# Second attention of a two-layer tower: attend in three fp16 passes, three tiles behind the scores

## The chip, the cores and the metric

The kernel runs on one core of one Trainium2 chip. The metric is the device time of one execution, in microseconds (us).

## What is computed

A batch of 16 sequences of 1024 tokens passes through an embedding with a width-9 window, an attention with softmax, a mixture of experts, a second attention and a second mixture of experts. The change lies in the second attention (`_L1_attn_ref`), which has no softmax: its weights are the squared positive part of the scores.

```python
norm = jnp.linalg.norm(x, axis=-1, keepdims=True) * jax.lax.rsqrt(jnp.float32(d))
xn = x / jnp.maximum(norm, EPS) * g
uv = jax.nn.silu(jnp.einsum('bnd,de->bne', xn, W_uv) + b_uv)
u, v, base = uv[..., :H], uv[..., H:2 * H], uv[..., 2 * H:]
q = base * gamma[0] + beta[0]
k = base * gamma[1] + beta[1]
qk = jnp.einsum('bns,bms->bnm', q, k) * jax.lax.rsqrt(jnp.float32(S))
attn = jnp.square(jax.nn.relu(qk))
gated = u * jnp.einsum('bnm,bmh->bnh', attn, v)
return jnp.einsum('bnh,hd->bnd', gated, W_o) + b_o
```

x is the layer-normed token vector of 64 values; 128 is the width of u, v, q and k. The result is added to h, and each batch's mean and variance are measured for the next layer norm.

## The kernel before

One batch is one sequence: 1024 tokens in 8 tiles of 128. `emit_attention1` (L1295) runs the five engines through the same order of batches, given by `turns` (L1342): a body without a batch (`b is None`) that only prepares batch 0, batch 0, a hardware loop of seven turns with two batches each, and batch 15. A body walks over the tiles m = 0 to 7. Each engine executes its own list in the order written, and engines meet only in semaphores (`Signal`, L47).

For tile m of batch b, in this order:

- TensorE, `scores` (L1387): six fp16 matmuls of 512 columns into the score buffer `sps[m % 2]`: q and k are each held as a high and a low fp16 part, and three products are added (high-high, high-low, low-high) for each half of the 1024 columns.
- VectorE (L1505): relu and scale from `sps` to `a_sb[m % 2]`, fp32.
- ScalarE (L1548): squares `a_sb` in place.
- TensorE, `attend` (L1397): adds v (tile m, 128x128) times `a_sb` into `ops`, in fp32, one tile behind the scores: in the order written, attend(m-1) follows scores(m).

After tile 7's attend VectorE multiplies `ops` by u (`gate_output`, L1480, at tile 0 of the next batch), TensorE projects it with W_o in fp32 (`project`, L1433, at tile 1), and VectorE adds the bias and then h (`add_projection`, L1484), takes the mean (`measure_mean`, L1490), GpSimd subtracts it (L1368), ScalarE squares (L1540) and VectorE sums (`measure_variance`, L1496).

Beside this the operands of the next batch are made, through one more PSUM buffer `pps`, which semaphore `p_free` hands from one user to the next (`operand`, L1409, at tiles 2 to 5):

- xT: GpSimd stages the normed x in three products and a copy, fp32, twice side by side (L1355 to L1365); TensorE transposes it (8 transposes, fp32); ScalarE copies it to fp16 `xs` (L1555); VectorE writes the low half of `xs` (L1514).
- base: four matmuls, Silu by ScalarE (L1557); then VectorE makes q and k in fp32 (`full`) and in fp16 (`high`) (L1520, L1522), and GpSimd the fp16 low parts (`low`, L1373).
- u: four matmuls, Silu (L1561). v: 24 matmuls of 128 columns, Silu to fp32 (L1564).

## Time and profile before

| what | value |
|---|---|
| time, median of 3 runs | 2966.23 us (2960.78 to 2969.25) |
| time of the profiled execution | 2966.41 us |
| its span | 2964.6 us |
| granted TensorE clock, mean | 0.954 |
| TensorE matmul busy | 2634.0 us, 89% |
| VectorE busy | 2137.4 us, 72% |
| ScalarE busy | 1961.9 us, 66% |
| GpSimd busy | 1164.9 us, 39% |

The second attention lies between about 2256 and 2773 us of the span. In that stretch no weights or activations are moved by DMA. Busy shares over the whole span mix five stages with different limits, so they say little on this one: its own rows stand below. A row of the timeline gives the start and the length of an instruction, both in us; instructions with one line and shape in a row are merged (xN), and square brackets give the idle time of the engine before it and who ended it.

### The profile page before, as it was taken

How to read it: one execution, taken by the hardware profiler on the slowest of the kernel's cores; microseconds unless marked ns; L12 is line 12 of the kernel's file. 1: busy time of each engine (PE TensorE's matmuls, PEld its weight loads, DVE VectorE, ACT ScalarE, POOL GpSimd, SP SyncE). 2: the span in 40 equal slices, each digit the busy share in tenths (PEclk: the TensorE clock that was granted, in tenths of full speed). 3: DMA queues.
4: the chain of work that ended last, by engine and by line, in shares of the span. 5: the costliest groups of instructions: out<-in, count | busy, mean ns of one | idle time of the engine just before them, and what ended most of it. 6: DMA issues, size and time to landing. Idle time of an engine off the chain costs nothing. (4 is left out here: it accounts for less than half of the span.)

```text
span 2964.6 us, 49800 instructions
## 1 busy us (share of the span) xinstructions
PE 2634.0 (89%) x18966; PEld 1031.0 (35%) x18966; DVE 2137.4 (72%) x3009; ACT 1961.9 (66%) x2875; POOL 1164.9 (39%) x1078
## 2 busy tenths in 40 slices
PE   6883999999999999999999759999996999999375
PEld 3441233222332322233222234444443454544221
DVE  3443898999888998989899855555554555555578
ACT  2322999999999999999999635555553444344153
POOL 5552433333443432343333134554543323222276
PEclk9996999999999999999999979999997999999687
DMA  7661211111211111121111012122120000000011
GB/s 198 173 176 29 49 34 47 42 40 38 50 41 36 44 48 31 47 50 33 45 42 42 9 42 75 58 82 62 62 83 1 1 0 0 0 0 0 1 57 57
DMA packets 87378, 142.61 MB, mean 48 GB/s; under 512 B 28563, under 2 KB 30869, under 8 KB 87317
## 3 DMA queue, kind: packets, MB, share of 16 engines
q1 hardware_dynamic: 75540, 99.84, 12.7%
q0 software_dynamic: 11776, 41.97, 4.9%
q8 instruction: 37, 0.61, 0.1%
q14 instruction: 25, 0.20, 0.0%
HBM read 78.29 MB, written 4.72 MB: 28 GB/s over the span
## 5 line engine op out<-in xcount | busy, mean ns | idle before, releaser
L754 DVE TENSOR_REDUCE nmax<-ring 128x1 f32<-128x1024 f32 x1024 | 1191.1, 1210 | 125.3 <-PE ring L680 122.3
L802 ACT ACTIVATE exps<-ring,nmax 128x1024 f32<-128x1024 f32 x1024 | 1140.0, 1114 | 112.2 <-DVE nmax L754 110.6
L680 PE MATMUL ring<-k_stack,q_stack 96*128 96x512 f16 x2048 | 624.5, 387 | 57.4 <-ACT exps L802 28.1
L694 PE MATMUL outT<-exps,vz 128*32 128x256 f32 x8192 | 640.7, 391 | 0.9 <-DVE gated L766 0.5
L836 POOL TENSOR_TENSOR vz<-v,rz 128x128 f32<-128x128 f32 x257 | 102.9, 401 | 893.2 <-DVE rz L761 829.7
L1091 ACT ACTIVATE hid<-hps,b 128x1024 f32<-128x1024 f32 x256 | 284.9, 1113 | 199.3 <-PE hps L1032 197.9
L1548 ACT ACTIVATE a<-a 128x1024 f32<-128x1024 f32 x128 | 135.3, 1057 | 271.1 <-DVE a L1505 271.1
L694 PEld LDWEIGHTS outT<-exps,vz 128*32 128x32 f32 x8192 | 169.1, 108 | 418.6 <-issue 392.9
L680 PEld LDWEIGHTS ring<-k_stack,q_stack 96*128 96x128 f16 x2048 | 122.7, 98 | 469.5 <-ACT exps L802 330.1
L1042 PE MATMUL yps<-hid,w 128*64 128x512 f32 x1024 | 266.9, 600 | 1.1 <-ACT hid L1091 1.1
L1505 DVE TENSOR_SCALAR a<-sps 128x1024 f32<-128x1024 f32 x128 | 156.6, 1224 | 126.5 <-PE sps L1393 125.0
L1404 PE MATMUL ops<-a,v 128*128 128x512 f32 x512 | 243.8, 598 | 2.3 <-ACT a L1548 1.1
L1148 POOL TENSOR_TENSOR acc<-acc,term 128x512 f32<-128x512 f32 x112 | 142.8, 1275 | 242.1 <-DVE term L1275 241.1
L1032 PE MATMUL hps<-xs,w1h 128*64 128x512 f16 x1024 | 198.2, 381 | 1.0 <-issue 0.9
L802 ACT ACTIVATION_READ_ACCUMULATOR exps<-ring,nmax 128x1 f32 x1024 | 198.1, 194 | 0.0
L1032 PE MATMUL hps<-xs,w1l 128*64 128x512 f16 x1024 | 198.1, 380 | 0.0
L1275 DVE SCALAR_TENSOR_TENSOR term<-yps,b,wb 128x512 f32<-128x512 f32 x112 | 84.0, 750 | 131.0 <-PE yps L1042 113.5
L251 POOL DMA_INDIRECT win<-in_table,idx x128 | 121.8, 952 | 88.9 <-PE psT L269 63.7
L376 DVE COPY winT<-psT 128x640 f32<-128x640 f32 x64 | 52.7, 823 | 127.3 <-PE psT L269 127.1
L848 POOL TENSOR_TENSOR split_lo<-split_in,split_hi 128x1024 f16<-128x1024 f32 x64 | 136.5, 2134 | 11.4 <-POOL split_hi L842 11.4
L269 PE MATMUL psT<-ident,win 128*128 128x128 f32 x640 | 93.3, 287 | 53.5 <-DVE winT L376 26.8
L1404 PEld LDWEIGHTS ops<-a,v 128*128 128x128 f32 x512 | 93.5, 190 | 94.7 <-issue 69.2
(264 smaller groups left out, 3512.9 us busy)
## 6 DMA issues: line engine op xcount, KB each, us to landing
wb<-m_spread SPq DMA_DIRECT2D x256, 128.0 KB, 3.0
q_stack<-split_hi SPq DMA_DIRECT2D x256, 64.0 KB, 2.0
k_stack<-split_hi SPq DMA_DIRECT2D x256, 64.0 KB, 2.0
q_stack<-split_lo SPq DMA_DIRECT2D x128, 64.0 KB, 2.0
k_stack<-split_lo SPq DMA_DIRECT2D x128, 64.0 KB, 2.0
out_h<-h SPq DMA_DIRECT2D x16, 256.0 KB, 2.0
win<-in_table,idx POOLq DMA_INDIRECT x128, 3.9
n_stack<-split_hi SPq DMA_DIRECT2D x16, 128.0 KB, 2.3
```

What stands on the lines that cost most here:

```text
L680: last = nc.tensor.matmul(tile[:, j * HALF:(j + 1) * HALF], q_st[e.group][:, e.head, e.tile * P:(e.tile + 1) * P], k_st[e.group][:, e.head ...
L694: last = nc.tensor.matmul(outT[h * DH:(h + 1) * DH, quarter], vz[:, e.n % EG, h * DH:(h + 1) * DH], e_sb[:, e.n % EG, h, quarter], start=f ...
L754: nc.vector.tensor_reduce(nmax[:, e.head:e.head + 1], ring[e.slot][:, :], axis=AX.X, op=ALU.max, negate=True).then_inc(max_done.sem, 1)
L802: nc.scalar.activation(e_sb[:, k, e.head, :], tile[:, :], ACT.Exp, bias=nmax[:, e.head:e.head + 1], scale=1.0, accum_out=zsum[:, k, e.head ...
L848: nc.gpsimd.tensor_tensor(lo[i][:, :], split_in[i][:, :], hi[i][:, :], ALU.subtract).then_inc(split_done.sem, 1)
L1032: last = nc.tensor.matmul(hps[ht % 2][half, cols], w1[:, ht, half], xs[par][:, cols], start=(n == 0), stop=(n == 1), skip_group_check=True)
L1042: last = nc.tensor.matmul(yps[expert % 2][half * D:(half + 1) * D, :], w2_sb[:, ht, :], hid[ht % 2][:, half * HALF:(half + 1) * HALF], sta ...
L1091: nc.scalar.activation(hid[ht % 2][:, :], hps[ht % 2][:, :], ACT.Gelu, bias=b1_sb[:, ht:ht + 1], scale=1.0 / WS).then_inc(gelu_done.sem, 1)
L1148: step(nc.gpsimd.tensor_tensor(acc[:, :], acc[:, :], term[e % 2][:, :], ALU.add))
L1404: last = nc.tensor.matmul(ops_[:, cols], v_sb[par][:, m * P:(m + 1) * P], a_sb[m % 2][:, cols], start=(m == 0), stop=(m == TILES - 1), ski ...
L1505: nc.vector.tensor_scalar(a_sb[m % 2][:, :], sps[m % 2][:, :], 0.0, S1 ** -0.5, ALU.max, ALU.mult).then_inc(relu_done.sem, 1)
L1548: nc.scalar.activation(a_sb[m % 2][:, :], a_sb[m % 2][:, :], ACT.Square).then_inc(a_ready.sem, 1)
```

## The change

- Attend is done like the scores: the weights are held as fp16 high part `a_h` and low part `a_l`, v as `v_hl`, and three fp16 products per half are added (high-high, v's low part with `a_h`, v's high part with `a_l`).
- The chain of a tile becomes: relu by VectorE to `a_r`; square to fp32 `a_f` by ScalarE; high part `a_h` by ScalarE (a second square with fp16 result) for even tiles and by GpSimd (a copy with fp16 result, `high_part`) for odd ones; low part `a_l` by VectorE (`low_part`, a_f minus a_h). The three are rings of four buffers, and attend runs three tiles behind the scores (`AHEAD`), into the next batch for tiles 5 to 7. VectorE's low part of tile m-2 stands ahead of the relu of tile m.
- The scores wait for a new semaphore `s_free`, given by ScalarE as it begins the tile two before.
- The normed x is staged by GpSimd as fp16 high and low part (`stage_part`), one batch earlier, spread over tiles 0 to 5, and transposed by fp16 matmuls with an identity; VectorE's low half of `xs` is gone.
- The operands of the next batch are made at tiles 0 (xT), 1 (base), 4 (u) and 5 (v). q and k in both precisions are made by ScalarE (`split_part`, tiles 2 and 3), not VectorE. ScalarE makes v twice, GpSimd its low part (`split_values`, tile 6).
- Gating moves to tile 2, projection to tile 3, mean to tile 4, centring to tile 5, its square to tile 6, variance to tile 7. The projection frees `pps` after its first addition.
- The values of weights are halved and W_o doubled (`VALUE_SCALE`). The hardware loop has six turns, and two batches more stand outside of it. In the embedding two semaphores are reset at the end.

```diff
+AHEAD = 3
+RINGA = 4
+VALUE_SCALE = 2.0
...
@@ -1343,37 +1359,75 @@
             body(None, 1, False, True)
             body(0, 0, False, True)
-            with eng.Fori(0, (NB - 2) // 2) as i:
+            with eng.Fori(0, (NB - 4) // 2) as i:
                 body(i * 2 + 1, 1, True, True, settle=False)
                 body(i * 2 + 2, 0, True, True)
-            body(NB - 1, 1, True, False)
+            body(NB - 3, 1, True, True, settle=False)
+            body(NB - 2, 0, True, True, stage=False)
+            body(NB - 1, 1, True, False, stage=False)
         @block.gpsimd
         def _(pool):
             xn_free.open(pool)
...
+            def step(ins):
+                ins.then_inc(pool_done.sem, 1)
+                pool.wait_ge(pool_done.sem, pool_done.take())
+            def stage_part(b, n):
+                x, xh, xl = x_f[:, :, :], xn[:, :, 0:D], xn[:, :, D:2 * D]
+                if n < 3:
+                    src, stat, op = ((batch(h_sb, b), mean, ALU.subtract), (x, r1, ALU.mult), (x, r2, ALU.mult))[n]
+                    step(nc.gpsimd.tensor_tensor(x, src, wide(batch(stat, b), D), op))
+                elif n == 3:
                     pool.wait_ge(xn_free.sem, xn_free.take())
+                    step(nc.gpsimd.tensor_copy(xh, x))
+                else:
+                    step(nc.gpsimd.tensor_tensor(xl, x, xh, ALU.subtract))
+                    pool.sem_inc(xn_ready.sem, 1)
+            def high_part(m):
+                pool.wait_ge(af_done.sem, af_done.take())
+                nc.gpsimd.tensor_copy(a_h[m % RINGA][:, :], a_f[m % RINGA][:, :]).then_inc(ah_done[1].sem, 1)
+            def split_low(i, par):
+                pool.wait_ge(split.sem, split.take())
+                nc.gpsimd.tensor_tensor(low[i][1 - par][:, :], full[i][:, :], high[i][1 - par][:, :],
+                                        ALU.subtract).then_inc(qk_ready.sem, 1)
+            def split_values(par):
+                pool.wait_ge(v_split.sem, v_split.take())
+                nc.gpsimd.tensor_tensor(v_hl[1 - par][1][:, :], v_f[:, :], v_hl[1 - par][0][:, :],
+                                        ALU.subtract).then_inc(v_ready.sem, 1)
+            def centre(at):
+                pool.wait_ge(mean_done.sem, mean_done.take())
+                nc.gpsimd.tensor_tensor(centred[:, :, :], batch(h_sb, at), wide(batch(mean, at), D),
+                                        ALU.subtract).then_inc(centred_done.sem, 1)
+            for n in range(5):
+                stage_part(0, n)
+            def body(b, par, has_prev, has_next, settle=True, stage=True):
+                ahead = 1 if b is None else b + 2
+                for m in range(TILES):
+                    if b is not None and m % 2:
+                        high_part(m)
+                    if stage and m <= 2:
+                        stage_part(ahead, m)
+                    if m in (3, 4) and has_next:
+                        split_low(m - 3, par)
+                    if m == 5 and has_prev:
+                        centre(b - 1)
+                    if m == 5 and stage:
+                        stage_part(ahead, 3)
+                        stage_part(ahead, 4)
+                    if m == 6 and has_next:
+                        split_values(par)
+                if b is not None and not has_next:
+                    centre(b)
                 if settle:
+                    for q in (xn_free, pool_done, split, v_split, mean_done, af_done):
                         q.settle(pool)
             turns(pool, body)
...
             def scores(par, m):
                 if m == 0:
                     pe.wait_ge(qk_ready.sem, qk_ready.take(2))
+                pe.wait_ge(s_free.sem, s_free.take())
...
                 if m == 0:
                     pe.wait_ge(gated_done.sem, gated_done.take())
-                    pe.wait_ge(p_free.sem, p_free.taken + 1)
+                    pe.wait_ge(v_ready.sem, v_ready.take())
+                vh, vl = (v[:, m * P:(m + 1) * P] for v in v_hl[par])
                 for j in range(2):
                     cols = slice(j * HALF, (j + 1) * HALF)
-                    last = nc.tensor.matmul(ops_[:, cols], v_sb[par][:, m * P:(m + 1) * P], a_sb[m % 2][:, cols],
-                                            start=(m == 0), stop=(m == TILES - 1), skip_group_check=True)
+                    for n, (v, a) in enumerate(((vh, a_h), (vl, a_h), (vh, a_l))):
+                        last = nc.tensor.matmul(ops_[:, cols], v, a[m % RINGA][:, cols], start=(m == 0 and n == 0),
+                                                stop=(m == TILES - 1 and n == 2), skip_group_check=True)
                 if m == TILES - 1:
                     last.then_inc(o_done.sem, 1)
...
-                        last = nc.tensor.transpose(pps[:, t * P:(t + 1) * P], xn[:, t, :], ident[:, :])
+                        last = nc.tensor.matmul(pps[:, t * P:(t + 1) * P], xn[:, t, :], ident_h[:, :], start=True,
+                                                stop=True)
...
-            def body(b, par, has_prev, has_next, settle=True):
+            def body(b, par, has_prev, has_next, settle=True, stage=True):
                 for m in range(TILES):
                     if b is not None:
                         scores(par, m)
-                        if m:
-                            attend(par, m - 1)
+                        if m >= AHEAD:
+                            attend(par, m - AHEAD)
                         elif has_prev:
-                            attend(1 - par, TILES - 1)
-                    if m == 1 and has_prev:
+                            attend(1 - par, TILES + m - AHEAD)
+                    if m == 3 and has_prev:
                         project()
-                    if has_next and 2 <= m <= 5:
-                        operand(("xT", "base", "u", "v")[m - 2])
+                    if has_next and m in (0, 1, 4, 5):
+                        operand({0: "xT", 1: "base", 4: "u", 5: "v"}[m])
                 if b is not None and not has_next:
-                    attend(par, TILES - 1)
+                    for m in range(TILES - AHEAD, TILES):
+                        attend(par, m)
                     pe.wait_ge(gated_done.sem, gated_done.take())
                     project()
                 if settle:
...
+            def low_part(m):
+                r, high_done = m % RINGA, ah_done[m % 2]
+                dve.wait_ge(high_done.sem, high_done.take())
+                nc.vector.tensor_tensor(a_l[r][:, :], a_f[r][:, :], a_h[r][:, :], ALU.subtract).then_inc(a_ready.sem, 1)
             def gate_output(par):
                 dve.wait_ge(o_done.sem, o_done.take())
                 nc.vector.tensor_tensor(gated[:, :], ops_[:, :], u_sb[par][:, :], ALU.mult).then_inc(gated_done.sem, 1)
             def add_projection(b):
                 dve.wait_ge(proj_done.sem, proj_done.take())
-                link(nc.vector.tensor_tensor(proj[:, :, :], pps[:, 0:HALF].rearrange("p (t d) -> p t d", d=D),
-                                             shared(bo_sb[:, :], TILES), ALU.add))
-                nc.vector.tensor_tensor(batch(h_sb, b), batch(h_sb, b), proj[:, :, :], ALU.add).then_inc(p_free.sem, 1)
+                nc.vector.tensor_tensor(proj[:, :, :], pps[:, 0:HALF].rearrange("p (t d) -> p t d", d=D),
+                                        shared(bo_sb[:, :], TILES), ALU.add).then_inc(p_free.sem, 1)
+                link(dve.drain())
+                nc.vector.tensor_tensor(batch(h_sb, b), batch(h_sb, b), proj[:, :, :], ALU.add)
             def measure_mean(b):
-                dve.drain()
+                link(dve.drain())
                 link(nc.vector.reduce_sum(batch(mean, b), batch(h_sb, b), AX.X))
                 nc.vector.tensor_scalar(batch(mean, b), batch(mean, b), 1.0 / D, None, ALU.mult).then_inc(mean_done.sem, 1)
...
-            def body(b, par, has_prev, has_next, settle=True):
+            def body(b, par, has_prev, has_next, settle=True, stage=True):
                 for m in range(TILES):
                     if b is not None:
+                        if m >= 2 or has_prev:
+                            low_part((m - 2) % TILES)
                         dve.wait_ge(s_done.sem, s_done.take())
-                        nc.vector.tensor_scalar(a_sb[m % 2][:, :], sps[m % 2][:, :], 0.0, S1 ** -0.5, ALU.max,
-                                                ALU.mult).then_inc(relu_done.sem, 1)
-                    if m == 0 and has_prev:
+                        nc.vector.tensor_scalar(a_r[m % 2][:, :], sps[m % 2][:, :], 0.0,
+                                                (S1 * VALUE_SCALE) ** -0.5, ALU.max, ALU.mult).then_inc(relu_done.sem, 1)
+                    if m == 2 and has_prev:
                         gate_output(1 - par)
-                    if m == 1 and has_prev:
+                    if m == 3 and has_prev:
                         add_projection(b - 1)
+                    if m == 4 and has_prev:
                         measure_mean(b - 1)
-                    if m == 2 and has_next:
-                        dve.wait_ge(xs_high.sem, xs_high.take())
-                        nc.vector.tensor_tensor(xs[LOWER, :], pps[LOWER, :], xs[LOWER, :],
-                                                ALU.subtract).then_inc(p_free.sem, 1)
-                    if m in (4, 5) and has_next:
-                        i = m - 4
-                        if i == 0:
-                            dve.wait_ge(base_done.sem, base_done.take())
-                        nc.vector.tensor_scalar(full[i][:, :], base[:, :], gb[:, i:i + 1], gb[:, i + 2:i + 3],
-                                                ALU.mult, ALU.add)
-                        nc.vector.tensor_scalar(high[i][1 - par][:, :], base[:, :], gb[:, i:i + 1],
-                                                gb[:, i + 2:i + 3], ALU.mult, ALU.add).then_inc(split.sem, 1)
-                    if m == 6 and has_prev:
+                    if m == 7 and has_prev:
                         measure_variance(b - 1)
                 if b is not None and not has_next:
+                    low_part(TILES - 2)
+                    low_part(TILES - 1)
                     gate_output(par)
                     add_projection(b)
                     measure_mean(b)
                     measure_variance(b)
                 if settle:
...
+            def split_part(i, out):
+                return nc.scalar.activation(out, base[:, :], ACT.Identity, bias=gb[:, i + 2:i + 3],
+                                            scale=gb[:, i:i + 1])
+            def body(b, par, has_prev, has_next, settle=True, stage=True):
+                nxt = 1 - par
                 for m in range(TILES):
                     if b is not None:
                         act.wait_ge(relu_done.sem, relu_done.take())
-                        nc.scalar.activation(a_sb[m % 2][:, :], a_sb[m % 2][:, :],
-                                             ACT.Square).then_inc(a_ready.sem, 1)
-                    if m == 4 and has_prev:
+                        act.sem_inc(s_free.sem, 1)
+                        if m % 2 == 0:
+                            nc.scalar.activation(a_h[m % RINGA][:, :], a_r[0][:, :], ACT.Square)
+                        nc.scalar.activation(a_f[m % RINGA][:, :], a_r[m % 2][:, :],
+                                             ACT.Square).then_inc(af_done.sem if m % 2 else ah_done[0].sem, 1)
+                    if m == 6 and has_prev:
                         square()
-                    if has_next and 2 <= m <= 5:
+                    if not has_next:
+                        continue
+                    if m in (0, 1, 4, 5):
                         act.wait_ge(p_done.sem, p_done.take())
-                        if m == 2:
-                            nc.scalar.activation(xs[:, :], pps[:, :], ACT.Copy).then_inc(xs_high.sem, 1)
-                        elif m == 3:
-                            nc.scalar.activation(base[:, :], pps[:, :], ACT.Silu, bias=w.bb[:, :],
-                                                 scale=1.0 / WS).then_inc(p_free.sem, 1)
+                    if m == 0:
+                        nc.scalar.activation(xs[:, :], pps[:, :], ACT.Copy).then_inc(p_free.sem, 1)
+                    elif m == 1:
+                        nc.scalar.activation(base[:, :], pps[:, :], ACT.Silu, bias=w.bb[:, :],
+                                             scale=1.0 / WS).then_inc(p_free.sem, 1)
+                    elif m in (2, 3):
+                        i = m - 2
+                        if i == 0:
                             act.drain().then_inc(base_done.sem, 1)
-                        elif m == 4:
-                            nc.scalar.activation(u_sb[1 - par][:, :], pps[:, :], ACT.Silu, bias=w.bu[:, :],
-                                                 scale=1.0 / WS).then_inc(p_free.sem, 1)
-                        else:
-                            nc.scalar.activation(v_sb[1 - par][:, :], pps[:, :], ACT.Silu,
-                                                 scale=1.0 / WS).then_inc(p_free.sem, 1)
+                            act.wait_ge(base_done.sem, base_done.take())
+                        split_part(i, high[i][nxt][:, :])
+                        split_part(i, full[i][:, :]).then_inc(split.sem, 1)
+                    elif m == 4:
+                        nc.scalar.activation(u_sb[nxt][:, :], pps[:, :], ACT.Silu, bias=w.bu[:, :],
+                                             scale=1.0 / WS).then_inc(p_free.sem, 1)
+                    elif m == 5:
+                        nc.scalar.activation(v_hl[nxt][0][:, :], pps[:, :], ACT.Silu, scale=1.0 / WS)
+                        nc.scalar.activation(v_f[:, :], pps[:, :], ACT.Silu, scale=1.0 / WS).then_inc(p_free.sem, 1)
+                        act.drain().then_inc(v_split.sem, 1)
```

## Rows read from the trace of the kernel before

**Rows 1.** Busy us by stretch: start:end, length; PE, PEld, DVE, ACT, POOL (count); clock, DMA.

```profile
2307.00:2368.00 61.00, 60.46 (x273) 30.36 (x272) 35.44 (x39) 26.05 (x26) 18.01 (x14) 1.00 0.00 1
2732.00:2775.00 43.00, 33.53 (x127) 16.22 (x125) 20.07 (x25) 13.10 (x14) 2.09 (x2) 0.93 0.00 0
```

**Rows 2.** Timeline of VectorE: the first and the last of 15 steady gatings (start, length).

```profile
2307.99 1.23 DVE L1482 TENSOR_TENSOR a_gated<-ops,u 128x1024 f32<-128x1024 f32 x1 [0.49 <-PE ops L1404]
...
2738.27 1.23 DVE L1482 TENSOR_TENSOR a_gated<-ops,u 128x1024 f32<-128x1024 f32 x1 [0.49 <-PE ops L1404]
```

**Rows 3.** Timeline of TensorE: a tile's scores and attend; project.

```profile
2578.38 0.38 PE L1393 MATMUL sps<-a_qh,a_kh 128*128 128x512 f16 x1
...
2579.67 1.88 PE L1404 MATMUL ops<-a,v 128*128 128x512 f32 x4
2581.39 0.38 PE L1393 MATMUL sps<-a_qh,a_kh 128*128 128x512 f16 x1
...
2741.39 1.89 PE L1436 MATMUL pps<-wo,a_gated 128*128 128x64 f32 x16
2743.12 0.38 PE L1393 MATMUL sps<-a_qh,a_kh 128*128 128x512 f16 x1
```

**Rows 4.** VectorE: timeline (projection; relu and variance), then its groups by line.

```profile
2313.03 0.69 DVE L1486 TENSOR_TENSOR a_proj<-pps,bo 128x512 f32<-128x512 f32 x1 [2.53 <-PE pps L1436]
2313.89 0.69 DVE L1488 TENSOR_TENSOR h<-h,a_proj 128x512 f32 x1 [0.17 <-DVE a_proj L1486]
...
2757.33 1.23 DVE L1505 TENSOR_SCALAR a<-sps 128x1024 f32<-128x1024 f32 x1 [1.79 <-PE sps L1393]
2758.47 0.68 DVE L1499 TENSOR_REDUCE stats<-a_centred 128x8 f32<-128x512 f32 x1
...
L1230 DVE TENSOR_TENSOR w1l<-w1s,w1h 128x2048 f16<-128x2048 f32 x1 | 2.3, 2293 | 0.0
```

**Rows 5.** Timeline of ScalarE: a square with the operation behind it, twice.

```profile
2316.82 1.06 ACT L1548 ACTIVATE a<-a 128x1024 f32<-128x1024 f32 x1 [5.23 <-DVE a L1505]
2317.79 1.01 ACT L1555 ACTIVATE a_xs<-pps 128x1024 f16<-128x1024 f32 x1
...
2567.22 1.06 ACT L1548 ACTIVATE a<-a 128x1024 f32<-128x1024 f32 x1 [2.55 <-DVE a L1505]
2568.18 1.10 ACT L1557 ACTIVATE base<-pps,buv_base 128x1024 f32<-128x1024 f32 x1
```

**Rows 6.** GpSimd's groups by line (line, shapes, count, busy us, mean ns).

```profile
L842 POOL TENSOR_TENSOR split_hi<-split_in,one 128x1024 f16<-128x1024 f32 x64 | 121.3, 1895 | 6.1 <-ACTq L813 6.1
...
L1373 POOL TENSOR_TENSOR a_kl<-a_k,a_kh 128x1024 f16<-128x1024 f32 x16 | 34.1, 2128 | 28.8 <-DVE a_kh L1522 28.8
L1362 POOL TENSOR_TENSOR xn<-xn,stats 128x512 f32<-128x512 f32 x32 | 33.4, 1044 | 5.5 <-POOL xn L1362 5.2
...
L1365 POOL COPY xn<-xn 128x512 f32<-128x512 f32 x16 | 9.8, 612 | 1.0
```

**Rows 7.** Timeline outside the stage: VectorE and GpSimd side by side; VectorE's group.

```profile
2864.66 1.95 DVE L1961 TENSOR_TENSOR m_z<-m_z,m_beta 128x512 f32<-128x512 f32 x1
2864.77 1.27 POOL L1833 TENSOR_TENSOR m_base<-y_all,m_b2s 128x512 f32<-128x512 f32 x1
...
2778.58 4.49 DVE L1673 TENSOR_TENSOR y_all<-h,stats 128x2048 f32<-128x2048 f32 x2 [0.53 <-PEq L406]
2780.96 9.17 POOL L1625 TENSOR_TENSOR y_all<-y_all,stats 128x2048 f32<-128x2048 f32 x2 [2.10 <-DVE y_all L1673]
...
2792.51 3.62 POOL L1625 TENSOR_TENSOR y_all<-y_all,stats 128x2048 f32<-128x2048 f32 x1 [2.38 <-DVE y_all L1673]
...
L1961 DVE TENSOR_TENSOR m_z<-m_z,m_beta 128x512 f32<-128x512 f32 x16 | 25.2, 1577 | 0.5
```

**Rows 8.** Timeline of VectorE: the last batch's last relu and gating.

```profile
2760.34 1.23 DVE L1505 TENSOR_SCALAR a<-sps 128x1024 f32<-128x1024 f32 x1 [1.20 <-PE sps L1393]
2764.73 1.22 DVE L1482 TENSOR_TENSOR a_gated<-ops,u 128x1024 f32<-128x1024 f32 x1 [3.17 <-PE ops L1404]
```

53 lines of the change are left out of this document (23 added, 30 removed).

## The prediction

> **What bounds the kernel now.** I read the page first: the stage of the change is about a sixth of the span, where TensorE's digit is 9. Then the busy time by stretches of that stage [rows 1]: in a steady stretch of 61 us TensorE is busy 60.46, VectorE 35.44, ScalarE 26.05, GpSimd 18.01, at a granted clock of 1.00 (2.4 GHz). TensorE is the bound and the other three have room. One batch takes (2738.27 - 2307.99) / 14 = 30.73 us, from one gating to the one 14 batches later [rows 2]. Then the order of time on TensorE [rows 3]: six score matmuls from 2578.38 to 2579.67, 1.29 us or 0.215 each; the fp32 attend, two matmuls recorded as four, to 2581.39, 1.72 us; project, 16 records, from 2741.39 to 2743.12, 1.73 us. A matmul of 128 columns is put at a quarter of 0.215, 0.054.
>
> **TensorE after the change.** Attend becomes six fp16 matmuls of the scores' shape: 1.29 us, so 0.43 less per tile and 3.4 per batch. Per batch: 16 x 1.29 (scores and attends) + 1.73 (project, still fp32) + 8 x 0.054 (xT, fp16 now) + 2 x 0.86 (base, u: four matmuls of 0.215 each) + 24 x 0.054 (v) = 25.8 us. If TensorE stayed the bound, 4.9 us a batch would go. What was gained must now be held by the others, whose sums are:
>
> VectorE. The relu stays (1.23, next SBUF-sourced operation 1.14 after its start [rows 4]). Added: eight low parts, fp32 minus fp16 to fp16. The same form over 2048 elements takes 2.293 [rows 4] against 0.69 for 512 in fp32 (the residual add, same rows), so 1024 cost 2.293 - 1024 x (2.293 - 0.69) / 1536 = 1.22. Gone: the low half of xs and four affine splits. Sum: 8 x (1.14 + 1.14, its successor also starting early) + gating 1.25 [rows 2] + projection add, link and residual add 1.55 [rows 4] + mean 1.05 (a reduction, a link, a short operation) + variance 0.7 = 22.8 us, waits excluded.
>
> ScalarE. Squares start 0.97 apart from the next operation [rows 5]. 12 squares (8 fp32 results, 4 high parts) 11.6, xs 1.0, base, u 2.1, four splits about 1.0 each (unseen; between the copy's 1.01 and base's 1.10, with a bias, and their successor starts early), v twice 2.0, square of centred 0.6 (half the width): 21.3 us. It fits.
>
> GpSimd [rows 6]. Three staging steps 1.04 each, copy 0.61, xl 1.04, two low parts and v's low part 2.13 each, centre 1.04 (staging's shape): 12.2 us. Four high parts by copy, fp32 to fp16, 1024 wide, are unseen. Below: more than the fp32 copy of half the width, 0.61; above: the multiply that makes an fp16 high part of this size, 1.90. I take 1.1, a little under twice 0.61, since the nearest row is a copy and an fp16 result costs nothing extra elsewhere (2.13 for 1024 against 1.04 for 512 in fp32). Sum 16.6 us.
>
> **The port.** The new low parts are VectorE operations with two inputs in SBUF, and that has a price here [rows 7]: the operation at 2864.66, 512 wide, takes 1.95 where the same shape takes 0.69 [rows 4]; GpSimd's addition of 1.27 began 0.11 later and was not stretched; 0.69 + 1.27 = 1.96. The other way round, two GpSimd products beginning at 2780.96 take 9.17 where each alone takes 3.62: 1.9 too much, about what was left of the VectorE pair that ended at 2783.07. So such operations exclude each other for their whole length, either can lose, and the loser pays the other's rest. Before the change the only such VectorE operation of a batch is the residual add, beside no GpSimd work. After it, GpSimd's 16.6 and VectorE's 8 x 1.22 + 0.69 = 10.5 share one thing: 27.1 us a batch, the largest sum of all.
>
> The Trainium skill states this in "SBUF — State Buffer", section "Who interferes with whom": a VectorE instruction with two SBUF inputs contends with a GpSimd instruction that reads SBUF, and the second fully blocks. By that rule the change pays with waiting what it saves in columns; the trace agrees (1.95 for 0.69), also in that it was not always the one recorded second that lost.
>
> **Walk through a batch.** Times from the start of the low part of tile 6 (slot 0). A slot on VectorE is: low part of tile m-2, relu of m, extras. relu(0) ends at 2.4. ScalarE then does two squares and xs: 3.0 us, to 5.4. TensorE's base stands behind xs and ahead of scores(2): 0.86, then scores to relu 1.5 (1.29 plus the last matmul's end and a semaphore): relu(2) starts at 7.8, whether or not the port was free, so the collisions of slots 0 to 2 are covered. Attend(7), gating to 10.35, low(1), relu(3) to 12.6. Attend(0) waits for the gating, project behind it: 10.4 + 1.29 + 1.93 = 13.6, projection add and residual add to 15.2. From here on without the port: low(2), relu(4) to 17.6; mean, low(3), relu(5) to 21.0; ScalarE's u after relu(4) (3.0), v 1.3, scores(6) 1.5: relu(6) starts at 23.5; low(5), relu(7), variance: the batch closes at 27.7 us.
>
> With the port: high(3) cannot start before ScalarE has squared tile 3 behind the q splits, 14.1, and delays the residual add by 0.5. Then split_low(0), 15.7 to 17.85, is ahead of low(2): relu(4) ends at 20.1 and not 17.6. The chain u, v, scores(6) puts relu(6) at 26.0. Low(5) meets centre or a staging step (+0.35), and split_values begins at 29.8 while low(6) of the next batch wants the port at 30.5: it gets it at 31.9. Period 31.8. Where VectorE wins at low(2) and low(6), as in the second pair of rows 7, 2.0 of this goes: 29.8. The middle is 30.8 against 30.73 now: the gain is eaten.
>
> **Other edits.** Attending three tiles late hides the longer chain square, high, low, attend inside a batch; it shows in the tail: before, relu(7) at 2760.34 to gating at 2764.73 [rows 8] is 4.4; after, copy 1.1 and low 1.22 come in and attend is 0.43 shorter: +1.9. The last batch has no splits and no staging: before, gating at 2738.27 [rows 2] to the end of relu(7) at 2761.57 is 23.3, with relu(0) ahead of it 24.8; after, VectorE's 22.8 less the first low part, and about 1 for meetings with high parts, 22.7: -2. The first batch lacks gating and projection on both sides: -0.5. Prologue: xl and its step (+1.2), xs without VectorE's low half (-1.2), splits on ScalarE about even: 0 to -0.5. Edges -1; each unseen piece could be off by 1 us. The unrolled loop (six turns, two more bodies), the new waits of scores on s_free and the semaphore reset in the embedding: 0, hidden since scores(m) needs only that ScalarE has begun tile m-2; unhidden, a semaphore costs under 0.1 us a tile. Waits added on GpSimd's queue: high(1) waits for ScalarE with stage1 and stage2 behind it, which nobody needs before base of the next batch; high(3) holds split_low(0), priced above. SP's queue has nothing in this. TensorE would be busy 84% of the time; the stretch with 78% shows a granted clock of 0.93 [rows 1], its drop in the tail's idle time; as TensorE isn't the path, I charge nothing.
>
> **Sum.** The profiled execution took 2966.4 us (span 2964.6), as the median, 2966.2. 2966.4 + 14 x (30.8 - 30.73) - 1 = 2966 us: no change. The walk's own range of 29.8 to 31.8 gives 2952 to 2980.
>
> **Rivals.**
> A. No port cost (the waits fall into covered slots, or mixed fp32/fp16 operations don't exclude each other): 27.7 a batch, 2966.4 - 14 x 3.03 - 1 = 2923. For it: three of nine possible meetings lie in covered slots, and no row shows this mix of types meeting. Against: 27.1 us of 27.7 on the port leave no room, and the 16 additions of that line average 1.58 us [rows 7].
> B. TensorE stays the bound: 25.8, 2966.4 - 14 x 4.9 - 1 = 2897. Against: the chains through xs and u, v alone make 27.7.
> C, on the other side. GpSimd's cast copy costs what the fp16 high part by multiply costs, 1.90 [rows 6]. Its place: high(3) ahead of the residual add and split_low(0), high(5) ahead of centre, low(5) and split_values. Each adds 0.8 to the walk, and stage 2 now also runs into low(1) by 0.8, with GpSimd at 19.8 us: 30.8 + 3 x 0.8 + 0.2 = 33.4, so 2966.4 + 14 x 2.7 - 1 = 3003. It decides (over 8.9 us, so 31.4 a batch) from about 1.3 us per copy. For it: that the earlier stage makes its fp16 high part by a multiply; against: the fp32 copy's 0.61 for 512.
>
> **Numbers.** Lock as walked 0.60, A 0.18, B 0.04, C 0.18. A change of 0.3% (8.9 us) is about what can be told from none. Within the first, faster 0.33, same 0.45, slower 0.22; A and B are faster, C slower: faster 0.20 + 0.22 = 0.42, same 0.27, slower 0.13 + 0.18 = 0.31. Range 2918 to 3000: it holds the first case whole (its own range, with the edges, is 2948 to 2984), most of A and half of C.
>
> **What would show it.** Low parts with a mean well above 1.22, near 1.7 to 2, and GpSimd's longer than in rows 6; VectorE's low part idle-free but stretched; TensorE waiting for relu and ScalarE; VectorE busy 85 to 95%. Low parts at 1.22 and a period under 28.5 prove A. A copy to fp16 over 1.5 proves C. relu(2) starting less than 5 us after relu(0)'s end would show the xs chain wrong. It is all wrong if TensorE's clock falls in the steady stretch, or if ScalarE's splits load tables.

## The result: 1.0% slower, and the profile after

| | before | after |
|---|---|---|
| median of 4 runs | 2965.67 us (2960.78 to 2969.25) | 2994.03 us (2991.90 to 2997.76) |
| after / before | | 1.0102, 95% interval 1.0089 to 1.0114 |
| one batch, steady | 30.73 us [rows 2] | 32.66 us (31.6 in six batches, 33.6 in seven) |

The forecast was 2966 us, no change, and of the three outcomes it held faster to be the likeliest (0.42). The kernel is slower, by more than the 0.3% that can be told from none. The range (2918 to 3000) holds the result, but only since rival C widened it: the walk's own cases end at 2984, and what C needed did not happen (see below). (2742.74 - 2318.10) / 13 = 32.66 us comes from VectorE's timeline of the changed kernel at the gating, first and last of the steady ones and three between; the rows of before are [rows 2]:

```profile
2318.10 1.23 DVE L1549 TENSOR_TENSOR a_gated<-ops,u 128x1024 f32<-128x1024 f32 x1
...
2578.78 1.23 DVE L1549 TENSOR_TENSOR a_gated<-ops,u 128x1024 f32<-128x1024 f32 x1
2612.35 1.23 DVE L1549 TENSOR_TENSOR a_gated<-ops,u 128x1024 f32<-128x1024 f32 x1 [0.47 <-PE ops L1462]
2644.04 1.22 DVE L1549 TENSOR_TENSOR a_gated<-ops,u 128x1024 f32<-128x1024 f32 x1
2742.74 1.22 DVE L1549 TENSOR_TENSOR a_gated<-ops,u 128x1024 f32<-128x1024 f32 x1
```

The batch from 2578.78 is one of the seven long ones (33.57), that from 2612.35 one of the six short ones (31.69). The batch after the last of them, in which nothing is staged, takes 27.66 (29.96 from relu(0) to relu(0)).

Busy time of two stretches of the stage in the changed kernel (columns as in [rows 1]):

```profile
2318.00:2380.00 62.00, 53.13 (x297) 26.93 (x295) 53.91 (x44) 43.89 (x44) 37.67 (x25) 0.97 0.00 1
2628.00:2690.00 62.00, 53.34 (x281) 25.96 (x278) 51.68 (x42) 43.18 (x43) 39.06 (x26) 0.97 0.00 0
```

Against [rows 1], TensorE went from 99% to 86% busy, VectorE from 58% to 87 and 83%, GpSimd from 30% to 61 and 63%, and the granted clock is 0.97 where it was 1.00: no engine is full, and TensorE now waits. The groups of the changed kernel that the change made or altered (line, names, shapes, count, busy us, mean ns, then idle time before them):

```profile
L1545 DVE TENSOR_TENSOR a_l<-a_f,a_h 128x1024 f16<-128x1024 f32 x128 | 210.0, 1640 | 5.1 <-POOL a_h L1391 2.6 <-issue 1.9
L1391 POOL CAST a_h<-a_f 128x1024 f16<-128x1024 f32 x64 | 84.6, 1322 | 210.6 <-ACT a_f L1617 210.6
L1395 POOL TENSOR_TENSOR a_ql<-a_q,a_qh 128x1024 f16<-128x1024 f32 x16 | 45.1, 2816 | 8.4 <-ACT a_q L1606 8.4
L1606 ACT ACTIVATE a_kh<-base,gb 128x1024 f16<-128x1024 f32 x16 | 19.6, 1227 | 0.0
```

The low part of the weights takes 1.64 us on average and 1.22 alone; GpSimd's low part of q takes 2.82 where that of k, the same shape, took 2.13 before [rows 6]. The port meetings that the forecast priced are there. VectorE's longest wait in total, 2318 to 2752 us (engine, tile and line waited for: us in total, times, longest); the next, 14.8, is for the projection:

```profile
DVE a_r L1575 <- PE sps L1449: 38.7, 25, 3.0
```

One wait dominates: the relu waiting for scores. In a long batch it is the relu of tile 2, 2.63 us in the one shown and 2.42 to 3.04 in the seven; a short batch has one of 1.35 there and in most cases one of 1.5 at tile 6. The changed kernel's VectorE, and TensorE in front of it (the fourth column group of a row is the work; in brackets the idle time before it and what ended it):

```profile
2602.69 1.21 DVE L1575 TENSOR_SCALAR a_r<-sps 128x1024 f32<-128x1024 f32 x1
...
2605.67 1.21 DVE L1575 TENSOR_SCALAR a_r<-sps 128x1024 f32<-128x1024 f32 x1
...
2610.65 1.23 DVE L1575 TENSOR_SCALAR a_r<-sps 128x1024 f32<-128x1024 f32 x1 [2.63 <-PE sps L1449]
...
2606.99 0.39 PE L1486 MATMUL pps<-a_xs,wuv_h 128*128 128x512 f16 x1 [2.70 <-ACT a_xs L1626]
...
2607.87 0.61 PE L1449 MATMUL sps<-a_qh,a_kh 128*128 128x512 f16 x1
...
2610.40 0.64 PE L1462 MATMUL ops<-a_h,v_h 128*128 128x512 f16 x1
```

The rows at 2602.69, 2605.67 and 2610.65 are relu(0), relu(1) and relu(2). Scores(2) take from 2607.87 to 2610.40, 2.53 us, where six such matmuls took 1.29 before [rows 3]. The granted clock says why. Windows of 2 us of the changed kernel, first of the long batch, then the same place of the short one:

```profile
2604.00:2606.00 2.00, 0.29 (x2) 0.00 (x0) 2.00 (x2) 1.98 (x3) 0.67 (x1) 1.00 0.00 0
2606.00:2608.00 2.00, 1.01 (x5) 0.53 (x6) 2.00 (x2) 1.94 (x3) 0.00 (x0) 0.97 0.00 0
2608.00:2610.00 2.00, 2.00 (x7) 0.63 (x5) 0.01 (x1) 1.17 (x2) 1.81 (x2) 0.50 0.00 0
2610.00:2612.00 2.00, 2.00 (x8) 0.82 (x7) 1.23 (x1) 0.01 (x1) 1.27 (x2) 0.68 0.00 0
...
2638.00:2640.00 2.00, 0.86 (x4) 0.20 (x2) 2.00 (x2) 2.00 (x3) 0.05 (x1) 1.00 0.00 0
2640.00:2642.00 2.00, 1.63 (x8) 0.79 (x9) 1.39 (x2) 1.93 (x3) 0.42 (x1) 1.00 0.00 0
```

TensorE waits 2.70 us for xs, runs, and 1 us later has the lower of its two levels, 0.50 (1.2 GHz), while scores(2), on which VectorE waits, are under way. In the short batch the same wait is 1.52 us (the first row is relu(0)):

```profile
2636.07 1.21 DVE L1575 TENSOR_SCALAR a_r<-sps 128x1024 f32<-128x1024 f32 x1
...
2640.37 0.39 PE L1486 MATMUL pps<-a_xs,wuv_h 128*128 128x512 f16 x1 [1.52 <-ACT a_xs L1626]
...
2642.74 1.22 DVE L1575 TENSOR_SCALAR a_r<-sps 128x1024 f32<-128x1024 f32 x1 [1.35 <-PE sps L1449]
```

There the clock stays at 1.00 and relu(2) waits 1.35. The two batches differ by 1.9 us: 1.3 come with the longer wait of relu(2), 0.4 between it and the gating (attend(7) runs at 0.68), and 0.2 ahead of relu(0), where more stretching by the port stands against shorter waits. Over the steady stretch the clock falls behind the wait for xs in seven batches, and they are the seven long ones.

Where the 28.2 us of the stage come from, by the start of relu(0) of each batch in both timelines:

| stretch | before | after | more |
|---|---|---|---|
| start of the stage to relu(0) of batch 0 | 23.0 | 24.95 | +2.0 |
| batch 0 | 27.69 | 29.15 | +1.5 |
| batches 1 to 14 | 430.29 | 454.60 | +24.3 |
| last batch and end | 36.4 | 36.8 | +0.4 |

### The profile page after: what moved, and what is told of

Its sections match the earlier page's. It is cut to its first block and busy times, and to the rows that moved or that the text cites. A ratio compares the mean times of both kernels' runs of the same rounds, so it can differ in the third digit from the quotient of the medians.

```text
span 2992.3 us, 50839 instructions
## 1 busy us (share of the span) xinstructions
PE 2594.5 (87%) x19222; PEld 1009.8 (34%) x19222; DVE 2285.2 (76%) x3059; ACT 2107.1 (70%) x3019; POOL 1327.1 (44%) x1174
## 5 line engine op out<-in xcount | busy, mean ns | idle before, releaser
L1545 DVE TENSOR_TENSOR a_l<-a_f,a_h 128x1024 f16<-128x1024 f32 x128 | 210.0, 1640 | 5.1 <-POOL a_h L1391 2.6
L1575 DVE TENSOR_SCALAR a_r<-sps 128x1024 f32<-128x1024 f32 x128 | 155.5, 1215 | 59.8 <-PE sps L1449 59.7
L1391 POOL CAST a_h<-a_f 128x1024 f16<-128x1024 f32 x64 | 84.6, 1322 | 210.6 <-ACT a_f L1617 210.6
L1616 ACT ACTIVATE a_h<-a_r 128x1024 f16<-128x1024 f32 x64 | 67.6, 1056 | 130.4 <-DVE a_r L1575 128.8
L1617 ACT ACTIVATE a_f<-a_r 128x1024 f32<-128x1024 f32 x128 | 133.8, 1046 | 29.2 <-DVE a_r L1575 28.0
```

The source lines that it names most:

```text
L1545: nc.vector.tensor_tensor(a_l[r][:, :], a_f[r][:, :], a_h[r][:, :], ALU.subtract).then_inc(a_ready.sem, 1)
L1575: nc.vector.tensor_scalar(a_r[m % 2][:, :], sps[m % 2][:, :], 0.0, (S1 * VALUE_SCALE) ** -0.5, ALU.max, ALU.mult).then_inc(relu_done.sem, 1)
L1617: nc.scalar.activation(a_f[m % RINGA][:, :], a_r[m % 2][:, :], ACT.Square).then_inc(af_done.sem if m % 2 else ah_done[0].sem, 1)
```

## Experiments

Each is the changed kernel with the edit shown; the ratio is to the kernel before, its 95% interval behind it. "Period" is the mean distance of the steady gatings in the execution that was profiled. My theory after the result: the port costs what the walk said, and what came on top is the wait for xs with the fallen clock behind it. Rivals: that the new operations are slow in themselves, that it is another product's place in TensorE's order, that the clock is innocent.

**1. Low parts with one input in SBUF.** A sum over the squares takes the subtraction's place; the low part stays zero.

```
-  nc.vector.tensor_tensor(a_l[r], a_f[r], a_h[r], ALU.subtract)
+  nc.vector.reduce_sum(low_sum[:, m:m + 1], a_f[r], AX.X)
```

> The low parts of the weights are replaced on VectorE by sums over the same a_f tile (one SBUF input, 1024 wide); a_l is zero throughout, so the third product of attend adds nothing. Waits and signals stay. Port theory (low parts and GpSimd's operations exclude each other): the sums take about 1.2 us each whatever GpSimd does, GpSimd's split of q's low part returns from 3.1 to 2.13 us, and a batch falls from 32.7 to 28 to 30 us (27.7 by the walk without the port, plus the residual add and the short operation of the mean that can still meet GpSimd): 2994 - 13 x (2.7 to 4.7), 2933 to 2959 us. Rival (VectorE's own sum and the chains through ScalarE set the pace, the meetings fall into waits): above 2980 us.

Measured: 2945.82 us, ratio 0.9937 (0.9920 to 0.9953), period 29.43. GpSimd's group for the low part of q in this kernel:

```profile
L1396 POOL TENSOR_TENSOR a_ql<-a_q,a_qh 128x1024 f16<-128x1024 f32 x16 | 34.5, 2158 | 9.1 <-ACT a_q L1609 9.1
```

VectorE's operation has the same length alone and now never more (1.21 on average), and the low part of q falls from 2.82 to 2.16. The sum also writes one column where the subtraction writes 1024, but that is not what it saves: gating has a 1024-wide output in SBUF and one input there, and takes 1.22 to 1.23 in all 16 batches of the changed kernel, also the one at 2578.78, beside a GpSimd multiply (2578.53, 1.04). So the second SBUF input is what costs, 32.66 - 29.43 = 3.2 us a batch. Not all of this is time on the port: here the clock falls behind the wait for xs in one batch of 13 (31.27 us). Without the batches with such a fall the two kernels stand at 29.3 and 31.6, 2.3 apart; the other 0.9 is the clock's.

**2. Both products behind the scores.** TensorE's order alone is changed; nothing is left out.

```
     scores(par, m)
+    if has_next and m in (2, 6):
+        operand({2: "base", 6: "v"}[m])
...
-    if has_next and m in (0, 1, 4, 5):
-        operand({0: "xT", 1: "base", 4: "u", 5: "v"}[m])
+    if has_next and m in (0, 4):
+        operand({0: "xT", 4: "u"}[m])
```

> Only TensorE's order changes: base is issued behind scores(2) and v behind scores(6), each ahead of that tile's attend, not ahead of the scores. Chain theory (relu(2) waits for scores(2) behind base behind xs, relu(6) for scores(6) behind v behind u): relu(2) starts 1.5 to 2.5 us earlier and the gap ahead of it on VectorE nearly goes; a batch falls by 1 to 2.5 us to 30.2 to 31.7, 2961 to 2981 us. Rival (VectorE's port waits take up whatever is freed, since GpSimd's work has to go through the same port): less than 0.5 us a batch, above 2987 us.

Measured: 2960.46, ratio 0.9986 (0.9977 to 0.9996), period 30.60, constant. The busy time of this kernel in one stretch, and VectorE's largest groups from 2318 to 2740:

```profile
2300.00:2560.00 260.00, 229.45 (x1289) 112.99 (x1288) 244.53 (x187) 188.53 (x189) 168.72 (x113) 1.00 0.00 0
```

```profile
L1548 DVE TENSOR_TENSOR a_l<-a_f,a_h 128x1024 f16<-128x1024 f32 x112 | 198.3, 1771 | 2.6 <-issue 1.9
L1578 DVE TENSOR_SCALAR a_r<-sps 128x1024 f32<-128x1024 f32 x111 | 134.5, 1212 | 0.0
```

VectorE is busy 94% of 260 us and its relu waits 0.0 where it waited 36.6 in the changed kernel; the clock is 1.00. It is bound by VectorE with its port time in it: what the order cost was 2.06 a batch, about half of it (32.66 - 31.6) the fallen clock.

**3. Which of the two products.** The same edit for base alone (e9), and for v alone (e10).

> The changed kernel with only the base product (four matmuls, 0.86 us) moved behind the scores of tile 2; the v product stays ahead of the scores of tile 6. With both moved the period fell from 32.66 to 30.60. If the fallen clock and the base product ahead of scores(2) are the larger part of that: 0.86 and some 0.7 of clock (1.24 us in 7 of 13 batches), 1.5 a batch, so 31.1 us and 2994 - 14 x 1.5 = 2973 us, granted clock 1.00 in every window of the steady stretch. If the two chains only hand their wait on to each other (what is freed ahead of relu(2) is waited ahead of relu(6)): under 0.5 a batch, above 2987 us.

> The changed kernel with only the v product (24 short matmuls, 1.3 us) moved behind the scores of tile 6; the base product stays ahead of the scores of tile 2. If the two chains add up, this is worth what is left of the 2.06 a batch beside the base product's 1.5, 0.5 us, and at most its own 1.3: 2976 to 2987 us, with the clock still at 0.50 behind the wait for xs in some batches. If they only hand their wait on: no more than 0.3 a batch, above 2989 us. If the clock's fall goes too, it is not the wait for xs alone that brings it.

Measured: base alone 2964.97 (10 runs), ratio 1.0001 (0.9989 to 1.0012), period 30.54; v alone 2996.87, ratio 1.0101 (1.0078 to 1.0124), period 33.00. Base alone does all of it, 2.1 a batch where 1.5 was expected. V alone falls on the side of the handed-on wait: relu(6) waits no more, but what it waited goes into low parts stretched by the port, and relu(2) still waits up to 3.6 us. Its whole runs can't be told from the changed kernel's (1.0102); the profiled execution is 0.3 a batch longer, with nine long batches for seven. So the place that costs is base ahead of scores(2). The expectation of a clock at 1.00 throughout failed; windows of 2 us of the kernel with base alone:

```profile
2326.00:2328.00 2.00, 1.32 (x16) 1.32 (x17) 2.00 (x3) 0.63 (x1) 0.44 (x1) 0.75 0.00 0
2328.00:2330.00 2.00, 2.00 (x14) 1.41 (x13) 1.86 (x2) 1.15 (x2) 0.03 (x1) 0.50 0.00 0
```

It still falls to 0.50, now behind the wait for u, in five of the 13 batches, and those take 30.47 where the others, at full clock, take 30.60. VectorE does wait in the five, 1.0 to 1.3 us for scores(6). But its next low part then takes 1.3 to 1.65 where it takes 2.05 in the others, and the one of tile 6 is shorter too: GpSimd works on while VectorE waits (a cast copy at 2329.97, the centring at 2330.97), and what VectorE loses to the clock it does not lose to the port. Ahead of relu(2) nothing pays the wait back.

**4. Work in the wait for xs.** Twelve repeated matmuls (2.6 us) ahead of base; they add to the sum in PSUM, so this kernel computes something else.

```
+    if m == 1 and has_prev:
+        for _ in range(2):
+            for j in range(2):
+                for n in range(3):
+                    nc.tensor.matmul(ops_[:, cols], v_hl[1 - par][0][:, 6 * P:7 * P], a_h[6 % RINGA][:, cols], ...)
```

> At tile 1 TensorE repeats the first product of attend(6) twelve times (2.6 us at full clock) in the time in which it waits for xs; the sums in ops are therefore wrong. Clock theory (in 7 of 13 steady batches the granted clock falls to 0.50 after this wait and stretches scores(2) and attend(7), about 1.9 us each time): all batches take about 31.6 us, no stretch at 0.50, 2994 - 7 x 1.9 = 2981 us. Rival (the two kinds of batch come from who gets the port at low(2) and the mean, and the clock beside it is free): no gain, 2994 us or more, since the filling can delay base.

Measured: 2988.13, ratio 1.0081 (1.0064 to 1.0097), mean period 32.15: 31.9 in eight batches, 32.6 in five. The fall behind xs is gone in all. The eight give the comparison that prices the clock: VectorE goes through them as through the long batches of the changed kernel (low(2) 2.06, the mean's multiply 2.01, low(5) 2.05, low(6) 2.6 to 3.1); only, in seven of them relu(2) waits 1.35 or 1.36 (row below) and not 2.4 to 3.0, and the batch takes 31.9 and not 33.57. So the fall ahead of relu(2) costs 1.7 us, and it, not who wins the port, makes the long batches long.

```profile
2477.62 1.23 DVE L1583 TENSOR_SCALAR a_r<-sps 128x1024 f32<-128x1024 f32 x1 [1.36 <-PE sps L1449]
```

In the five longer ones the clock falls elsewhere, behind the wait for u, and relu(2) waits 2.1 to 2.2 us:

```profile
2492.00:2494.00 2.00, 2.00 (x20) 1.28 (x18) 2.00 (x3) 0.42 (x1) 0.00 (x0) 0.67 0.00 0
2494.00:2496.00 2.00, 2.00 (x6) 0.76 (x5) 0.96 (x2) 2.00 (x3) 1.30 (x2) 0.50 0.00 0
...
2510.20 1.23 DVE L1583 TENSOR_SCALAR a_r<-sps 128x1024 f32<-128x1024 f32 x1 [2.17 <-PE sps L1449]
```

The same fall costs nothing in the kernel with base alone. Here it leaves TensorE behind with the added matmuls still to do: it is busy without a break up to base, which starts at 2507.84, 0.9 after ScalarE has finished xs (2506.96). So the half of the promised gain that did not come is in part lost to the added work itself. Why the clock falls at one wait for u and not at another, no run told: in this kernel and in the one with base alone nearly all of them are 1.94 us long.

**5. Experiments 1 and 2 together.** Are the port and the order one cost or two?

> e1 and e2 together: the low parts are one-input sums (a_l is zero, the third product adds nothing) and base and v stand behind the next tile's scores. If port and chain are two costs that both stood in the 32.7 us: 26 to 27.5 us a batch (TensorE's own sum is 25.8, VectorE's 22.8 plus 1.9 for the mean's short operation), 2907 to 2926 us. Rival (they are one cost seen from two sides: VectorE's port waits only fill what the chain leaves): not under 29 us a batch, 2940 us or more.

Measured: 2920.74, ratio 0.9852 (0.9836 to 0.9868), period 27.7, just above what was expected. Without the order's cost, and with the clock at 1.00 in both kernels, the port is worth 30.60 - 27.7 = 2.9, with it 3.2. The two edits bring 5.0 together and 3.2 and 2.1 apart: two costs that nearly add up. TensorE is at last near full:

```profile
2300.00:2560.00 260.00, 249.48 (x1446) 127.98 (x1445) 221.41 (x206) 203.67 (x206) 156.44 (x124) 1.00 0.00 0
```

**6. All high parts on ScalarE.** GpSimd's cast copies go; nothing is left out. First in the changed order (e3), then with experiment 2's (e6).

```
-  if m % 2 == 0:
-      nc.scalar.activation(a_h[m % RINGA], a_r[0], ACT.Square)
+  nc.scalar.activation(a_h[m % RINGA], a_r[m % 2], ACT.Square)
...
-  if b is not None and m % 2:
-      high_part(m)
```

> GpSimd's four high parts a batch go to ScalarE (a second square for odd tiles too). Port theory: 4.2 us less on the port; high(3) no longer stands ahead of split_low(0). ScalarE gets four squares of 0.97 more: about 22.3 + 3.9 = 26.2 us a batch, and xs, u stay behind two squares as now, base behind one more. A batch falls by 1 to 2 us: 2968 to 2981 us. Rival (ScalarE's chains set the pace): a batch gets longer, up to 34 us, 3000 us or more.

> e2 and e3 together, nothing left out: base and v behind the next scores, all high parts by ScalarE. Port theory: GpSimd's and VectorE's two-input work is 22.7 us a batch and no longer the largest sum; ScalarE's is about 25.7, TensorE's 25.8; with some waits left 27 to 28.5 us a batch, 2920 to 2940 us, below both kernels. Rival (ScalarE becomes the bound, with chains behind it): 30 us or more, above 2950 us.

Measured: e3 2968.12, ratio 1.0015 (1.0005 to 1.0024), at the edge of what was expected; e6 2948.13, ratio 0.9950 (0.9933 to 0.9966), period 29.6 in most batches. e6 beats both kernels, but lies 8 us above the upper end of what was expected. VectorE's longest wait in it, 2318 to 2700:

```profile
DVE stats L1568 <- ACT a_centred L1604: 23.6, 13, 1.8
```

VectorE now waits 1.8 us a batch for ScalarE's square of centred, which stands behind the added high parts; the expectation left that queue out. ScalarE is busy 224 of 260 us, VectorE 217.

**7. The mean's short operation on ScalarE.** With experiment 2's order, the 128x8 multiply by 1/64 that takes 2.0 us in most batches is moved off VectorE.

```
-  nc.vector.tensor_scalar(batch(mean, b), batch(mean, b), 1.0 / D, None, ALU.mult)
+  nc.scalar.activation(batch(mean, b), batch(mean, b), ACT.Copy, scale=1.0 / D)
```

> e2 with the short operation of the mean (128x8, 2.0 us beside split_low(1) instead of 0.17) moved to ScalarE's tile 5. If the loss at the port only moves (the next low part then meets the same split_low(1)): low(3) takes over 1.2 to 1.8 us of it, the batch stays at 30.6 within 0.4 us, 2955 to 2966 us. Rival (the short operation is a cost of its own): 1.8 us a batch less, about 2937 us.

Measured: 2958.90, ratio 0.9979 (0.9970 to 0.9989), period 30.53 in twelve of the 13 batches, for 30.60. The kernel's VectorE behind the mean's reduction:

```profile
2418.02 0.69 DVE L1565 TENSOR_REDUCE stats<-h  x1 [0.24 <-DVEq L1564]
2418.62 3.20 DVE L1549 TENSOR_TENSOR a_l<-a_f,a_h 128x1024 f16<-128x1024 f32 x1
```

The 2.0 us did not go: the low part behind it takes 3.20. This is what the walk's lower end missed. GpSimd's low parts of q and k occupy the port for two times 2.13 us, and whichever VectorE operation comes in that time pays; to win one meeting is to lose the next.

**8. No low part of the weights.** Experiment 2's order, two products in attend; fp32 squares, low parts and GpSimd's copies are left out, so weights have fp16 precision.

```
-  for n, (v, a) in enumerate(((vh, a_h), (vl, a_h), (vh, a_l))):
+  for n, (v, a) in enumerate(((vh, a_h), (vl, a_h))):
```

> e2 with the low part of the weights left out altogether: ScalarE squares once, straight to fp16, no a_f, no a_l, no high part on GpSimd, two products in attend. The weights of values keep fp16 precision alone. TensorE's sum falls to 22.4 us a batch, VectorE's to 14, ScalarE's to 18, the port has no two-input VectorE operation but the residual add. With the chains through xs and u 23 to 25 us a batch: 2868 to 2894 us. Rival (the chains through ScalarE and project set the pace at 26 to 27.7 by themselves): 2907 to 2929 us.

Measured: 2842.73, ratio 0.9591 (0.9575 to 0.9607), period 22.7, below what was expected (23 to 25): that had added waits on the chains to TensorE's own 22.4, and TensorE has none left. The second square of the even tiles is gone too, so the chain through xs is shorter; what this brings by itself was not measured. Busy time:

```profile
2300.00:2560.00 260.00, 259.25 (x1549) 138.21 (x1548) 167.57 (x158) 207.43 (x206) 139.95 (x104) 1.00 0.00 0
```

TensorE is the bound again, at 99.7%. It is no replacement for the kernel as it stands, but it tells the price: beside experiment 2's 30.60, the weights' low part, with the squares and copies made for it, costs 7.9 us of a batch, of which its own matmuls are 8 x 0.43 = 3.4.

**9. The prologue.** GpSimd's staging of the second batch is held until VectorE has prepared the weights.

```
+  dve.sem_inc(prepped.sem, 1)          # behind VectorE's last preparation
+  pool.wait_ge(prepped.sem, prepped.take())   # ahead of GpSimd's loop
```

> The changed kernel with GpSimd's staging of the second batch held, in the prologue alone, until VectorE has prepared the weights (2261.4 to 2265.1 is where they overlap). If the longer prologue is GpSimd and VectorE in each other's way: VectorE's last three preparations fall from 1.12, 1.01 and 1.38 to the 0.36, 0.28 and 0.56 that they took before the change, relu(0) of the first batch comes 2.3 us earlier (2278.7 for 2280.98 at the same start of the stage), and the whole is 2992 us. If the prologue is longer for other reasons (the splits now on ScalarE, the added operations): relu(0) moves by less than 0.5 us.

Measured: 2992.73, ratio 1.0098 (1.0081 to 1.0115); from the first staging to relu(0) 2277.04 - 2254.15 = 22.9 us, as before the change, for 24.95. VectorE's preparations, first in the changed kernel, then with the staging held:

```profile
2261.55 1.12 DVE L1538 CAST wuv_h<-wuv 128x384 f16<-128x384 f32 x1
2262.70 1.01 DVE L1539 TENSOR_TENSOR bv_hl<-buv_v,bv_hl 1x128 f16<-1x128 f32 x1
2263.72 1.38 DVE L1540 TENSOR_TENSOR wuv_l<-wuv,wuv_h 128x384 f16<-128x384 f32 x1
```

```profile
2259.67 0.36 DVE L1540 CAST wuv_h<-wuv 128x384 f16<-128x384 f32 x1
2260.06 0.28 DVE L1541 TENSOR_TENSOR bv_hl<-buv_v,bv_hl 1x128 f16<-1x128 f32 x1
2260.36 1.31 DVE L1542 TENSOR_TENSOR wuv_l<-wuv,wuv_h 128x384 f16<-128x384 f32 x1
```

Two of three fall as expected; the third still meets GpSimd's staging, which begins at 2260.18. The trace shows relu(0) 2.0 us earlier; whole runs can't tell it from nothing.

## Why the prediction was wrong

**What held.** The sums: TensorE near 25.8 (experiment 5 at 27.7 has it 96% busy), the low part 1.22 alone, GpSimd's cast copy 1.04 alone (1.1 taken), so rival C, which needed 1.3, is refuted: the time came near its 3003 by another way. The port: it is there, 3.2 and 2.9 a batch by experiments 1 and 5. The chain through xs: relu(2) was put 5.4 us behind relu(0)'s end, and in the short batches it is 2642.74 - 2637.28 = 5.46. The upper end of the walk: 31.8 for a short batch's 31.6, and in the short batch from 2612.35 relu(4) ends 9.8 us behind the gating's end where the walk has 20.1 - 10.35, and relu(6) starts 15.8 behind it where the walk has 26.0 - 10.35.

**What looks right and is not.** The walk without the port, 27.7, which is rival A's period, equals experiment 5's only by luck, as that kernel has another order. In the order that was forecast experiment 1 measured 29.4. Of the 1.7 between, 1.05 are VectorE's wait for ScalarE's square of centred, which the walk left out; the rest was not broken down. So the walk had the port's cost too large (31.8 - 27.7 = 4.1, for 2.3 at full clock) and the rest too short, and the two errors cancel near 31.6. The forecast also counts as agreement that not always the one recorded second lost. In [rows 7] the VectorE addition, recorded 0.11 us ahead of GpSimd's, is the one stretched: the rows bear out that one excludes the other, and leave open which one waits.

**Step 1 that failed: "as TensorE isn't the path, I charge nothing" for the clock.** The text had named what would make it all wrong, a clock that falls in the steady stretch, and priced it at zero. The slip is that an engine that is not the bound can be on the path for 3 us in 32: at scores(2) VectorE waits for TensorE, and scores(2) stand right behind a TensorE wait of 2.70 us. There relu(2) comes 6.75 us behind relu(0)'s end and not 5.4. The seven long batches cost 33.57 - 31.6 = 2.0 each (1.7 by experiment 4), 1.06 a batch on average, 14 us in all. The walk also put the base product ahead of scores(2) without asking what it would be worth behind them. Experiment 3 (e9) says 2.1 of 32.66, clock and product together: by itself it brings the kernel back to its old time.

**Step 2 that failed: the middle between 29.8 and 31.8.** The lower end rested on VectorE winning two meetings and 2.0 us going with them. In the short and long batches alike the wins are made up: where low(2) takes 2.06, the mean's short operation behind it takes 2.01 (rows under the last heading); where low(2) takes 3.15, the short one takes 0.17:

```profile
2619.07 3.15 DVE L1545 TENSOR_TENSOR a_l<-a_f,a_h 128x1024 f16<-128x1024 f32 x1
...
2624.32 0.17 DVE L1562 TENSOR_SCALAR stats<-stats  x1
```

Experiment 7 took the short one away, and the next low part paid. The walk counted the port's losers one by one instead of the time GpSimd holds it while VectorE has nothing else to do. The right value was the upper end; 0.8 us a batch (31.6 - 30.8) in 13 batches is 10 us.

**Step 3 that failed: the edges, -1.** They are +3.9: the prologue +2.0, in which staging the second batch early meets VectorE's preparations (experiment 9 brings it back, 1.5 of it in the preparations themselves), batch 0 +1.5, and the last +0.4 where the walk had the tail +1.9 and the last batch -2. The sum had priced the prologue's operations and not where they meet. Batch 0 is step 1 again: the clock falls to 0.50 behind TensorE's wait for u, 2300 to 2304, while scores(6) are under way. The kernel of experiment 4 has the same order up to there, its clock stays at 1.00, and its batch 0 takes 27.67, as before the change. VectorE's relu(6), first in the changed kernel, then in that one:

```profile
2304.09 1.23 DVE L1575 TENSOR_SCALAR a_r<-sps 128x1024 f32<-128x1024 f32 x1 [2.22 <-PE sps L1449]
```

```profile
2302.55 1.23 DVE L1583 TENSOR_SCALAR a_r<-sps 128x1024 f32<-128x1024 f32 x1 [0.64 <-PE sps L1449]
```

Against the miss, the batch without staging took 29.96 from relu(0) to relu(0), 0.8 less than the 30.8 put down for it. Together, with batches cut at relu(0) throughout, 14 + 10 + 4.9 - 0.8 = 28 us, the whole miss.

**Terms that were mis-sized without deciding.** ScalarE's splits follow each other 1.14 apart (1.23 long) where 1.0 was taken, some 0.6 us a batch more on ScalarE, which has room (44 of 62 us busy). The mean's "short operation" was put in at next to nothing and takes 2.0 in eight of the 13 steady batches.

## What to carry to other kernels

When a change takes time off the busiest engine, price the new sums, then find the few places where the new bound still waits for the old one, and ask of each what stands ahead of the waited-for work in that queue: here four matmuls in the wrong place were worth the whole loss. Two engines that share a port are one resource; add up the time they hold it, and do not credit a meeting won while the other still has work for the port. An engine with room still has a clock that its waits can lower, and a low clock costs what the engine that waits for it cannot make up elsewhere: nothing ahead of relu(6) in the steady batches here, 1.7 us ahead of relu(2).
